# A two-layer decoder on eight cores: two loads swap queues, the first feed-forward's silu stays in PSUM, and loads, fills and a cross-attention tail move

## The chip, the cores and the metric

The kernel runs on the eight cores of one Trainium2 chip. Each core computes one of the eight batch rows of the input by itself; the cores exchange nothing. The time is device microseconds of the slowest core.

On a core, TensorE (PE) multiplies matrices, VectorE (DVE), ScalarE (ACT) and GpSimd (POOL) do elementwise work, and SyncE (SP) issues most DMAs. PE writes to PSUM, eight banks of 128 x 512 floats; weights and most tiles lie in SBUF.

## The reference

Two layers, each a self-attention, a cross-attention over a context of 361 rows of 192, and a mixture of experts, each behind a LayerNorm and added to x. A core has 100 rows of 256.

```python
x = x + attn0(ln(x))    # 16 heads of 16, no mask, no output matrix
x = x + xattn0(ln(x), ctx, mask)   # 16 heads of 16, Wq Wk Wv Wo
x = x + ffn0(ln(x))     # sigmoid router, top 4 of 16 experts (2 of 4 groups),
                        # experts of width 64, a shared expert of width 512
x = x + attn1(ln(x))    # 16 heads, causal, biases, Wo
x = x + xattn1(ln(x), ctx)         # one head of 256, biases
x = x + ffn1(ln(x))     # softmax router, top 2 of 8 experts of width 704

# ffn0, combine[s, e] is 0 for experts that are not chosen:
shared = (silu(xf @ shared_gate_w.T) * (xf @ shared_up_w.T)) @ shared_down_w.T
h = silu(einsum('sc,ech->esh', xf, gate_w)) * einsum('sc,ech->esh', xf, up_w)
ffn0 = shared + einsum('esh,ehc->sc', h * combine.T[:, :, None], down_w)
```

## The kernel before

The program of each engine is written out by hand, instruction after instruction, and the engines meet by semaphores; nothing else orders the work. Every feed-forward computes all experts and weighs them with `comb`, which is zero for those not chosen.

*LayerNorm* (six, numbered 0 to 5): DVE takes mean and variance of x and adds epsilon (`veps`), POOL raises it to the power -1/2 (`rstd`, L342), DVE makes `xn` (L664), PE transposes it (L1000), ACT and DVE copy it out as `xh` and `xl`. So POOL stands in the chain of each LayerNorm, at the place in its order where `inverse_deviation(n)` is written.

*Split weights.* A float32 weight is split in a rounded part `w_rounded` (ACT, L451; two pieces by POOL) and what is left, `w_rest = w_raw - w_rounded` (POOL, L367; a few pieces by DVE, L680), and a product takes three passes (L1218 to L1220). The weights of the first feed-forward come in three chunks of 1,536 KB with six pieces each (chunk 0 is the shared expert, chunks 1 and 2 are eight experts each), those of the second in 16 chunks of three pieces. SP issues these loads with `load_chunk`.

*The first feed-forward* (`feed_forward(0)` on PE, ACT and DVE). PE makes gate and up of a chunk in two PSUM banks (`gate_up`), ACT takes the silu of gate into `sg` (L546), and DVE makes `hidden` (`gated`): for chunk 0 in one product, `sg` times up (L913); for chunks 1 and 2 first `tw = sg * comb` (L916) and then `tw` times up (L922). PE transposes `hidden` (`turn`, L1248), ACT copies the rounded part (`hiddenTh`, L555), DVE the rest (`hiddenTl`, `turned_rest`, L938), and PE multiplies with the down weights (L1218 to L1220). At the end DVE adds to x (L964). The gate of chunk c lies in bank 0, 2 or 7, its up in bank 1, 3 or 4.

*Around it.* The first cross-attention ends at DVE's x add L835. Then come, on PE, the context keys of the second layer (L1015, eight passes), LayerNorm 2 and the feed-forward. PE, ACT and POOL wait there for one semaphore, `ld.l1`, that counts twelve loads of the second layer; POOL needs the router matrices `rT` of them, which it splits (L399, L401), PE needs `wkvx`. Keys of the first cross-attention are stacked by eight small DMAs from SBUF to SBUF (`kS`, L307), which SP issues when the keys are there.

*Fills.* `keep_warm(n, bank)` (L995) makes PE multiply a zero tile n times; the products are never read.

Queues: SP's and ACT's DMA issues are each in program order. ACT issues `wqkv0` (768 KB), `ident` (64 KB), `hmask` and `causal`; SP issues everything else. Ahead of the first chunk lie x (100 KB), ctx (271 KB), wkv0 (384 KB), wq0 and wo0 (512 KB each), mask (35 KB) on SP's, with hmask (6 KB) and causal (39 KB) on ACT's.

## Time and profile before

| | |
|---|---|
| median of three runs | 163.67 us (163.43 to 164.48) |
| profiled execution | 163.8 us, of which 162.0 are the span of core 5, the slowest core |
| spans of the cores 0 to 7 | 159.6, 157.7, 160.8, 155.8, 157.4, 162.0, 160.9, 157.1 us |
| busy on core 5 | PE 140.8 us (87%), POOL 106.1 (65%), ACT 94.5 (58%), DVE 92.8 (57%) |
| moved by DMA on core 5 | 27.84 MB, mean 172 GB/s |

The time of an execution is the span of its slowest core and 1.8 us around it. Times in the timeline are microseconds from the first instruction of that core. A row of the timeline can hold several instructions of one kind (x4), and its busy time is then that of all of them from the start of the first to the end of the last. Matmuls are pipelined, so that those of PE overlap; the step from one start to the next is what they cost.

### The profile page before, as it was taken

The page shows a single profiled execution, that of the slowest core. Times are in us where ns is not written, and L with a number is a line of the kernel's source. Part 1 is how long each engine was busy: PE and PEld are TensorE (multiplying, and loading weights), DVE is VectorE, ACT ScalarE, POOL GpSimd, SP SyncE. Part 2 cuts the span into 40 slices and gives each one's busy share as a digit, 9 for nine tenths or more (in the row PEclk, how much of TensorE's full clock was granted, in tenths as well). Part 3 has the DMA queues.
Part 4 walks back from the last instruction along what each step waited for, and adds up shares of the span by engine and source line. Part 5 has one row for each costly group of instructions (what it writes and reads, how often), then busy time and mean ns, then how long its engine had stood idle before and what let it go on. Part 6 is the DMA issues. An engine that isn't in the chain of part 4 may idle for free.

```text
span 162.0 us, 2715 instructions; the slowest of 8 cores (155.8 to 162.0 us)
## 1 busy us (share of the span) xinstructions
PE 140.8 (87%) x938; PEld 112.6 (69%) x938; DVE 92.8 (57%) x231; ACT 94.5 (58%) x204; POOL 106.1 (65%) x100
## 2 busy tenths in 40 slices
PE   7199999989947998069999997899999899999992
PEld 2086786667724675069477654479999899989992
DVE  0436646998751279996667152553525478686331
ACT  2013775799970796046796457344347696895230
POOL 1306138899326999900699958199908999999900
PEclk9999999999996899758999999999999999999999
DMA  4899983368938999103990000000289999920000
GB/s 105 232 276 217 332 277 113 88 203 251 326 124 266 320 316 362 55 0 95 352 376 8 0 0 0 0 4 0 74 296 365 324 293 342 346 107 0 0 4 25
DMA packets 6429, 27.84 MB, mean 172 GB/s; under 512 B 1692, under 2 KB 3024, under 8 KB 4496
## 3 DMA queue, kind: packets, MB, share of 16 engines
q1 hardware_dynamic: 5874, 26.77, 51.0%
q10 hardware_dynamic: 542, 0.90, 2.1%
q8 instruction: 8, 0.13, 0.3%
q14 instruction: 5, 0.04, 0.1%
HBM read 26.82 MB, written 0.10 MB: 166 GB/s over the span
## 4 chain that ended last, share of the span: by engine, by line
PE 50%; DMA 23%; DVE 9%; SPq 8%; ACT 5%; issue 2%; POOL 0%; ACTq 0%; DVEq 0%
DMA w_raw<-ffn_in 9%; PE ps L1218 8%; PE ps L1219 8%; PE ps L1220 8%; DMA bvx<-bvx_in 6%; DVE tw L916 5%; DMA ident<-ident_in 4%; DMA kS<-kTl 4%; SPq L312 3%; PE ps L1042 3%; PE ps L1010 3%; PE ps L1015 3%; PE ps L1248 2%; SPq L307 2%; PE ps L1057 2%
## 5 line engine op out<-in xcount | busy, mean ns | idle before, releaser
L367 POOL TENSOR_TENSOR w_rest<-w_raw,w_rounded 128x512 fp32r<-128x512 f32 (+2 forms) x55 | 88.3, 1642 | 12.6 <-ACT w_rounded L451 12.4
L451 ACT ACTIVATE w_rounded<-w_raw 128x704 fp32r<-128x704 f32 (+2 forms) x64 | 44.6, 745 | 6.2 <-DMA w_raw<-ffn_in 6.1
L1218 PE MATMUL ps<-w_rounded,xh 128*100 128x352 f32 (+1 forms) x76 | 25.6, 336 | 0.0
L1219 PE MATMUL ps<-w_rest,xh 128*100 128x352 f32 (+1 forms) x76 | 25.4, 334 | 0.0
L1220 PE MATMUL ps<-w_rounded,xl 128*100 128x352 f32 (+1 forms) x76 | 25.3, 333 | 0.0
L1218 PE MATMUL ps<-w_rounded,hiddenTh 128*100 128x256 f32 x56 | 17.5, 312 | 0.8 <-DVE hiddenTl L938 0.8
L928 DVE SCALAR_TENSOR_TENSOR hidden<-sg,comb,ps 100x352 f32<-100x352 f32 x16 | 9.2, 578 | 13.7 <-PE ps L1220 9.8
L342 POOL TENSOR_TENSOR rstd<-veps,mhalf 100x1 f32<-100x1 f32 x6 | 3.3, 554 | 20.0 <-DVE veps L654 20.0
L1219 PE MATMUL ps<-w_rest,hiddenTh 128*100 128x256 f32 x56 | 16.3, 291 | 0.0
L1220 PE MATMUL ps<-w_rounded,hiddenTl 128*100 128x256 f32 x56 | 16.2, 289 | 0.0
L555 ACT ACTIVATE hiddenTh<-ps 128x300 fp32r<-128x300 f32 (+2 forms) x19 | 7.8, 410 | 13.3 <-PE ps L1248 13.3
L938 DVE TENSOR_TENSOR hiddenTl<-ps,hiddenTh 128x300 fp32r<-128x300 f32 (+2 forms) x19 | 8.8, 463 | 9.9 <-ACT hiddenTh L555 9.5
L680 DVE TENSOR_TENSOR w_rest<-w_raw,w_rounded 128x704 fp32r<-128x704 f32 (+1 forms) x11 | 14.2, 1301 | 0.0
L546 ACT ACTIVATE sg<-ps 100x352 f32<-100x352 f32 (+1 forms) x19 | 9.2, 482 | 8.6 <-PE ps L1220 8.6
L1248 PE MATMUL ps<-ident,hidden 100*128 100x100 f32 x56 | 8.6, 265 | 5.8 <-DVE hidden L922 5.8
L1220 PEld LDWEIGHTS ps<-w_rounded,xl 128*100 128x100 f32 x76 | 12.5, 164 | 0.8
L1219 PEld LDWEIGHTS ps<-w_rest,xh 128*100 128x100 f32 x76 | 12.5, 164 | 0.7
L1218 PEld LDWEIGHTS ps<-w_rounded,xh 128*100 128x100 f32 x76 | 12.5, 164 | 0.7
L995 PE MATMUL ps<-idle 128*128 128x512 bf16 x33 | 11.2, 455 | 1.2 <-DVE idle L746 1.2
L1248 PEld LDWEIGHTS ps<-ident,hidden 100*128 100x128 f32 x56 | 7.3, 151 | 6.7 <-DVE hidden L922 6.2
L1218 PEld LDWEIGHTS ps<-w_rounded,hiddenTh 128*100 128x100 f32 x56 | 9.7, 174 | 1.4 <-DVE hiddenTl L938 1.4
L521 ACT ACTIVATE pX<-pX,mx 100x361 f32<-100x361 f32 x16 | 9.5, 600 | 0.5 <-DVE mx L777 0.5
(181 smaller groups left out, 271.9 us busy)
## 6 DMA issues: line engine op xcount, KB each, us to landing
w_raw<-ffn_in SPq DMA_DIRECT2D x12, 1088.0 KB, 7.0
w_raw<-ffn_in SPq DMA_DIRECT2D x3, 1536.0 KB, 17.2
w_raw<-ffn_in SPq DMA_DIRECT2D x4, 960.0 KB, 7.2
wqkv<-wqkv_in ACTq DMA_DIRECT2D x1, 768.0 KB, 7.4
wqkv<-wqkv_in SPq DMA_DIRECT2D x1, 768.0 KB
wq<-wq_in SPq DMA_DIRECT2D x1, 512.0 KB
wo<-wo_in SPq DMA_DIRECT2D x1, 512.0 KB
wkv<-wkv_in SPq DMA_DIRECT2D x1, 384.0 KB, 9.7
```

The source lines that it names most:

```text
L367: pool.tensor_tensor(rest[f][s][:, cols], raw[f][s][:, cols], rounded[f][s][:, cols].bitcast(F32), ALU.subtract).then_inc(weights[f].rest_ ...
L451: act.activation(rounded[f][s][:, cols], raw[f][s][:, cols], ACT.Copy).then_inc(weights[f].rounded, 1)
L521: act.activation(pX[:, h % RING, 0:S], pX[:, h % RING, 0:S], ACT.Exp, scale=-1.0, bias=mx[:, h:h + 1], accum_out=sm[:, h:h + 1]).then_inc( ...
L546: act.activation(sg[c % len(sg)][:, 0:F.W], ps[0:T, gate_bank(f, c), 0:F.W], ACT.Silu).then_inc(q.silu, 1)
L680: dve.tensor_tensor(rest[1][s][:, cols], raw[1][s][:, cols], rounded[1][s][:, cols].bitcast(F32), ALU.subtract) \
L928: dve.scalar_tensor_tensor(h, sg[c % len(sg)][:, 0:F.W], comb[:, e:e + 1], up, ALU.mult, ALU.mult) \
L938: dve.tensor_tensor(hiddenTl[c % 2][:, 0:n, :], ps[:, turned_bank(f, c), 0:n * T].rearrange("p (b t) -> p b t", b=n), hiddenTh[c % 2][:, 0 ...
L995: pe.matmul(ps[:, bank, :], idle[:, 0:128], idle[:], start=True, stop=True)
L1218: pe.matmul(out, lh, rh, start=start, stop=False)
L1219: pe.matmul(out, lh, rl, start=False, stop=False)
L1220: return pe.matmul(out, ll, rh, start=False, stop=stop)
L1248: last = pe.transpose(ps[:, turned_bank(f, c), T * j:T * j + T], hidden[:, 128 * b:128 * b + 128], ident[0:T, 0:T])
```

## The change

1. `wqkv0` goes from ACT's queue to SP's, second behind x; `ident` is now first on ACT's.
2. The fills ahead of LayerNorm 0 go from 8 to 13; two fills in the first self-attention and three in the second go away.
3. SP issues chunk 1 of the first feed-forward between the two stackings of keys, in place of ahead of both. The twelve loads of the second layer are counted on three semaphores: `ld.r` (routers, `bqk1`, `cb0`), `ld.xkv` (`bqkx`, `wkvx`) and `ld.l1` (the other six). The first two sets are issued ahead of chunk 2. Each engine waits for the set that it needs.
4. POOL's order: two `w_rest` pieces go from behind `rstd` of LayerNorm 2 to ahead of it.
5. For chunks 1 and 2 of the first feed-forward, ACT writes silu over gate in PSUM, and DVE reads it there for `tw`.
6. In the first cross-attention, the order of the last turned reciprocal (DVE) and of the output projections (PE) changes.
7. The three semaphores of LayerNorm's statistics become one, `ln.moments`.

```diff
@@ sync
             sp.dma_start(x[:], x_in).then_inc(ld.x, 16)
+            sp.dma_start(wqkv0[:], wqkv0_in).then_inc(ld.w0, 16)
...
-            for c in range(FFN[0].chunks - 1):
-                load_chunk(0, c)
-
+            load_chunk(0, 0)
...
+                if m == 0:
+                    load_chunk(0, 1)
+            for dst, src in ((rT[0], r0_in), (rT[1], r1_in), (bqk1, bqk1_in)):
+                sp.dma_start(dst[:], src).then_inc(ld.r, 16)
...
@@ pool
-            pool.wait_ge(ld.l1, 16 * L1_LOADS)
+            pool.wait_ge(ld.r, 16 * R_LOADS)
...
+            rests(0, own[0][9:11])
             inverse_deviation(2)
-            rests(0, own[0][9:])
+            rests(0, own[0][11:])
...
+            pool.wait_ge(ld.l1, 16 * L1_LOADS)
             pool.wait_ge(ln.norm, 4 * KD)
@@ scalar
-            act.dma_start(wqkv0[:], wqkv0_in).then_inc(ld.w0, 16)
             act.dma_start(ident[:], ident_in).then_inc(ld.ident, 16)
...
-                    act.activation(sg[c % len(sg)][:, 0:F.W], ps[0:T, gate_bank(f, c), 0:F.W], ACT.Silu).then_inc(q.silu, 1)
+                    gate = ps[0:T, gate_bank(f, c), 0:F.W]
+                    act.activation(gate if f == 0 and c > 0 else sg[c % len(sg)][:, 0:F.W], gate, ACT.Silu).then_inc(q.silu, 1)
...
-            act.wait_ge(ld.l1, 16 * L1_LOADS)
+            act.wait_ge(ld.xkv, 16 * XKV_LOADS)
@@ vector
+                if h == H - 3:
+                    x0_turned_reciprocal(g - 1)
...
-                if h % HG == 2 and h > HG:
+                if h % HG == 2 and HG < h < H - 2:
...
-                                          sg[c % len(sg)][:].rearrange("p (e r) -> p e r", e=n_e),
+                                          ps[0:T, gate_bank(f, c), 0:F.W].rearrange("p (e r) -> p e r", e=n_e),
...
@@ tensor
-            keep_warm(8, 0)
+            keep_warm(13, 0)
...
-            self_attention(0, [lambda: x0_keys(0, 0), lambda: x0_keys(0, 1), lambda: keep_warm(1, 3), lambda: keep_warm(1, 3)])
+            self_attention(0, [lambda: x0_keys(0, 0), lambda: x0_keys(0, 1), lambda: None, lambda: None])
...
+                if h == H - 2:
+                    x0_project(0)
...
-                if h in (H - 3, H - 2):
-                    x0_project(h - (H - 3))
+            x0_project(1)
...
-            pe.wait_ge(ld.l1, 16 * L1_LOADS)
+            pe.wait_ge(ld.xkv, 16 * XKV_LOADS)
...
-            self_attention(1, [lambda: None, lambda: keep_warm(1, 1), lambda: keep_warm(1, 1), lambda: keep_warm(1, 1)])
+            self_attention(1, [lambda: None, lambda: None, lambda: None, lambda: None])
```

DVE in the first feed-forward, before; `tw_65` and `tw_66` are the two buffers of `tw`, `w_rest_75` a piece of the second feed-forward's weights:

```order
L857 TENSOR_SCALAR comb<-ps,total 100x16 [waits r0_seq]
L916 TENSOR_TENSOR tw_66<-sg_63,comb 100x512 [waits f0_silu,r0_comb]
L922 TENSOR_TENSOR hidden<-tw_66,ps 100x512 [waits f0_u_mm,f0_tw]
L938 TENSOR_TENSOR hiddenTl_69<-ps,hiddenTh_67 128x400 [waits f0_hT]
L916 TENSOR_TENSOR tw_65<-sg_64,comb 100x512 [waits f0_silu]
L922 TENSOR_TENSOR hidden<-tw_65,ps 100x512 [waits f0_u_mm,f0_tw]
L938 TENSOR_TENSOR hiddenTl_70<-ps,hiddenTh_68 128x400 [waits f0_hT]
L680 TENSOR_TENSOR w_rest_75<-w_raw_72,w_rounded_78 128x704 [waits w1_rounded]
L938 TENSOR_TENSOR hiddenTl_69<-ps,hiddenTh_67 128x400 [waits f0_down,f0_hT]
```

and after:

```order
L866 TENSOR_SCALAR comb<-ps,total 100x16 [waits r0_seq]
L926 TENSOR_TENSOR tw_66<-ps,comb 100x512 [waits f0_silu,r0_comb]
L932 TENSOR_TENSOR hidden<-tw_66,ps 100x512 [waits f0_u_mm,f0_tw]
L948 TENSOR_TENSOR hiddenTl_69<-ps,hiddenTh_67 128x400 [waits f0_hT]
L926 TENSOR_TENSOR tw_65<-ps,comb 100x512 [waits f0_silu]
L932 TENSOR_TENSOR hidden<-tw_65,ps 100x512 [waits f0_u_mm,f0_tw]
L948 TENSOR_TENSOR hiddenTl_70<-ps,hiddenTh_68 128x400 [waits f0_hT]
L687 TENSOR_TENSOR w_rest_75<-w_raw_72,w_rounded_78 128x704 [waits w1_rounded]
L948 TENSOR_TENSOR hiddenTl_69<-ps,hiddenTh_67 128x400 [waits f0_down,f0_hT]
```

The order is the same; the two `tw` (L916, now L926) read `ps` in place of `sg`. Lines behind the change stand some lines later.

POOL from the end of its pieces in the first cross-attention to those of the second feed-forward, before:

```order
L367 TENSOR_TENSOR w_rest_74<-w_raw_71,w_rounded_77 128x512 [waits w0_rounded]
L399 CAST rhl<-rT 128x2x16 [waits ld_l1]
L401 TENSOR_TENSOR rhl<-rT,rhl 128x2x16 [waits r0_split]
L399 CAST rhl<-rT 128x2x8
L401 TENSOR_TENSOR rhl<-rT,rhl 128x2x8 [waits r1_split]
L403 TENSOR_SCALAR bqk<-bqk 128x2
L342 TENSOR_TENSOR rstd<-veps,mhalf 100x1 [waits ln_var]
L367 TENSOR_TENSOR w_rest_74<-w_raw_71,w_rounded_77 128x512 [waits w0_rounded] x9
L367 TENSOR_TENSOR w_rest_75<-w_raw_72,w_rounded_78 128x704 [waits w1_rounded] x2
```

and after:

```order
L372 TENSOR_TENSOR w_rest_74<-w_raw_71,w_rounded_77 128x512 [waits w0_rounded]
L404 CAST rhl<-rT 128x2x16 [waits ld_r]
L406 TENSOR_TENSOR rhl<-rT,rhl 128x2x16 [waits r0_split]
L404 CAST rhl<-rT 128x2x8
L406 TENSOR_TENSOR rhl<-rT,rhl 128x2x8 [waits r1_split]
L408 TENSOR_SCALAR bqk<-bqk 128x2
L372 TENSOR_TENSOR w_rest_74<-w_raw_71,w_rounded_77 128x512 [waits w0_rounded] x2
L347 TENSOR_TENSOR rstd<-veps,mhalf 100x1 [waits ln_moments]
L372 TENSOR_TENSOR w_rest_74<-w_raw_71,w_rounded_77 128x512 [waits w0_rounded] x7
L372 TENSOR_TENSOR w_rest_75<-w_raw_72,w_rounded_78 128x704 [waits w1_rounded] x2
```

The split of the routers waits for four loads (`ld_r`) in place of twelve, and two of the nine `w_rest` pieces stand ahead of `rstd`.

SP from the first chunk to the last load of the second layer, before (rows of one kind between those shown are left out):

```order
L283 DMA x<-x_in 100x256
L284 DMA ctx<-ctx_in 96x2x361
...
L294 DMA w_raw_71<-ffn_in 128x3072 x2
L307 DMA kS<-kTh 64x362 [waits x0_kl,x0_kh]
...
L307 DMA kS<-kTh 64x362 [waits x0_stacked,x0_kl,x0_kh]
...
L294 DMA w_raw_71<-ffn_in 128x3072
L312 DMA rT<-r_in 128x32
L312 DMA rT<-r_in 128x16
...
L312 DMA wkvx<-wkvx_in 96x1024
...
L315 DMA bvx<-bvx_in 100x256
L294 DMA w_raw_72<-ffn_in 128x1920 [waits x_done]
```

and after:

```order
L283 DMA x<-x_in 100x256
L284 DMA wqkv_81<-wqkv_in 128x1536
L285 DMA ctx<-ctx_in 96x2x361
...
L295 DMA w_raw_71<-ffn_in 128x3072
L306 DMA kS<-kTh 64x362 [waits x0_kl,x0_kh]
...
L295 DMA w_raw_71<-ffn_in 128x3072
L306 DMA kS<-kTh 64x362 [waits x0_stacked,x0_kl,x0_kh]
...
L310 DMA rT<-r_in 128x32
...
L313 DMA wkvx<-wkvx_in 96x1024
L295 DMA w_raw_71<-ffn_in 128x3072
L317 DMA wqkv<-wqkv_in 128x1536
```

`wqkv` is second on the queue, one chunk in place of two stands ahead of the first stacking, and the router matrices and `wkvx` come ahead of the third chunk.

## Rows read from the trace of the kernel before

**Rows 1.** The cores: span from first to last instruction, mean granted TensorE clock.

```profile
core 1: 157.7 us, clock 0.968
...
core 5: 162.0 us, clock 0.968
```

**Rows 2.** Timeline, core 5, DVE: start us, us, engine, line, operation [idle before, releaser].

```profile
46.56 0.42 DVE L835 TENSOR_TENSOR x<-x,ps 100x256 f32<-100x256 f32 x1 [0.77 <-PE ps L1184]
...
58.77 0.69 DVE L913 TENSOR_TENSOR hidden<-sg,ps 100x512 f32<-100x512 f32 x1 [0.80 <-ACT sg L546]
...
61.15 8.20 DVE L916 TENSOR_TENSOR tw<-sg,comb 100x512 f32<-100x512 f32 x1 [0.17 <-ACT sg L546]
...
70.47 0.68 DVE L916 TENSOR_TENSOR tw<-sg,comb 100x512 f32<-100x512 f32 x1
...
77.09 0.42 DVE L964 TENSOR_TENSOR x<-x,ps 100x256 f32<-100x256 f32 x1
```

**Rows 3.** Timeline, core 5, POOL, before and in the first feed-forward.

```profile
44.20 1.28 POOL L367 TENSOR_TENSOR w_rest<-w_raw,w_rounded 128x512 fp32r<-128x512 f32 x1 [2.83 <-ACT w_rounded L451]
49.74 0.21 POOL L399 CAST rhl<-rT 128x32 fp32r<-128x32 f32 x1 [4.26 <-DMA bvx<-bvx_in]
...
51.41 17.39 POOL L367 TENSOR_TENSOR w_rest<-w_raw,w_rounded 128x512 fp32r<-128x512 f32 x13
```

**Rows 4.** Timeline, core 5, PE, the same stretch.

```profile
49.73 4.39 PE L1015 MATMUL ps<-ctx,wkvx 96*128 96x361 f32 x8 [3.21 <-DMA bvx<-bvx_in]
...
74.38 0.28 PE L1218 MATMUL ps<-w_rounded,hiddenTh 128*100 128x256 f32 x1
...
74.73 0.28 PE L1218 MATMUL ps<-w_rounded,hiddenTh 128*100 128x256 f32 x1
```

**Rows 5.** Timeline, core 1, PE and DVE, the same stretch.

```profile
44.71 2.59 PE L1015 MATMUL ps<-ctx,wkvx 96*128 96x361 f32 x8
44.91 0.42 DVE L835 TENSOR_TENSOR x<-x,ps 100x256 f32<-100x256 f32 x1 [0.77 <-PE ps L1184]
...
47.30 0.56 PE L1000 MATMUL ps<-ident,xn 100*128 100x100 f32 x2
...
48.85 0.24 PE L1211 MATMUL ps<-rhl,xl 128*100 128x32 f32 x1
...
54.53 0.51 PE L1248 MATMUL ps<-ident,hidden 100*128 100x100 f32 x4
...
55.19 9.55 DVE L916 TENSOR_TENSOR tw<-sg,comb 100x512 f32<-100x512 f32 x1 [0.17 <-ACT sg L546]
...
72.34 0.42 DVE L964 TENSOR_TENSOR x<-x,ps 100x256 f32<-100x256 f32 x1
```

**Rows 6.** One line, L680, core 5: duration in ns (min/median/max), first and last start.

```profile
L680 DVE TENSOR_TENSOR w_rest<-w_raw,w_rounded x11: 880/952/2246, 72.3 to 145.6; 128x704 fp32r<-128x704 f32 x10, 128x768 fp32r<-128x768 f32 x1
```

**Rows 7.** Timeline, core 5, PE: the opening, and two later stages.

```profile
1.19 3.59 PE L995 MATMUL ps<-idle 128*128 128x512 bf16 x8 [1.19 <-DVE idle L746]
8.46 0.59 PE L1000 MATMUL ps<-ident,xn 100*128 100x100 f32 x2 [3.67 <-DMA ident<-ident_in]
...
9.70 3.27 PE L1010 MATMUL ps<-xnT,wqkv 128*128 128x100 f32 x16
...
25.59 0.56 PE L1000 MATMUL ps<-ident,xn 100*128 100x100 f32 x2 [0.33 <-DVE xn L664]
...
80.43 2.00 PE L1010 MATMUL ps<-xnT,wqkv 128*128 128x100 f32 x16
...
105.58 0.56 PE L1000 MATMUL ps<-ident,xn 100*128 100x100 f32 x2 [0.81 <-DVE xn L664]
```

**Rows 8.** Timeline, core 5, ACT: its first rounding of weights.

```profile
21.84 2.19 ACT L451 ACTIVATE w_rounded<-w_raw 128x512 fp32r<-128x512 f32 x4 [0.58 <-DMA w_raw<-ffn_in]
```

**Rows 9.** The page, core 5: GB/s moved in 40 slices of 4.05 us.

```profile
GB/s 105 232 276 217 332 277 113 88 203 251 326 124 266 320 316 362 55 0 95 352 376 8 0 0 0 0 4 0 74 296 365 324 293 342 346 107 0 0 4 25
```

**Rows 10.** The chain that ended last, core 5, second self-attention: start us, us, what.

```profile
88.06 0.22 PE ps L995
```

More of the change, by code:

```diff
@@ L212, in decoder @@
         centred, mv = ps[0:T, 5, 0:D], ps[0:T, 5, 510:512]
-        ld = sems("ld", "x ident hmask const w0 kv0 x0 l1")
+        ld = sems("ld", "x ident hmask const w0 kv0 x0 r xkv l1")
         f_in = [stack.enter_context(nc.semaphore(f"f_in{c}")) for c in range(2 * FFN[1].per_region)]
-        ln = sems("ln", "stat aggr var centred rstd norm turned xT_act xT_dve")
+        ln = sems("ln", "moments centred rstd norm turned xT_act xT_dve")
         x_done = sems("x", "done").done
@@ L229, in decoder @@
         result = sems("out", "stored")
-        L1_LOADS = 12
+        R_LOADS, XKV_LOADS, L1_LOADS = 4, 2, 6
         PIECES = (6, 3)
@@ L307, in _ @@
                     sp.dma_start(kS[dst, g, :].bitcast(F32), src[rows, m, :].bitcast(F32)).then_inc(x0.stacked, 16)
-            load_chunk(0, FFN[0].chunks - 1)
-            l1 = [(rT[0], r0_in), (rT[1], r1_in), (bqkx, bqkx_in), (wkvx, wkvx_in), (wqkv1, wqkv1_in), (bqk1, bqk1_in),
-                  (wo1, wo1_in), (wqxT, wqxT_in)]
+                if m == 0:
+                    load_chunk(0, 1)
+            for dst, src in ((rT[0], r0_in), (rT[1], r1_in), (bqk1, bqk1_in)):
+                sp.dma_start(dst[:], src).then_inc(ld.r, 16)
+            sp.dma_start(cb0[:], cb0_in.partition_broadcast(T)).then_inc(ld.r, 16)
+            for dst, src in ((bqkx, bqkx_in), (wkvx, wkvx_in)):
+                sp.dma_start(dst[:], src).then_inc(ld.xkv, 16)
+            load_chunk(0, 2)
+            l1 = [(wqkv1, wqkv1_in), (wo1, wo1_in), (wqxT, wqxT_in)]
             for dst, src in l1:
                 sp.dma_start(dst[:], src).then_inc(ld.l1, 16)
-            rows = [(cb0, cb0_in), (bv1, bv1_in), (bo1, bo1_in), (bvx, bvx_in)]
+            rows = [(bv1, bv1_in), (bo1, bo1_in), (bvx, bvx_in)]
             for dst, src in rows:
@@ L340, in inverse_deviation @@
             def inverse_deviation(n):
-                pool.wait_ge(ln.var, n + 1)
+                pool.wait_ge(ln.moments, 3 * n + 3)
                 pool.tensor_tensor(rstd[:], veps[:], mhalf[:], ALU.pow).then_inc(ln.rstd, 1)
@@ L649, in layer_norm @@
                     dve.wait_ge(x_done, n)
-                dve.bn_stats(stats[:], x[:]).then_inc(ln.stat, 1)
-                dve.wait_ge(ln.stat, n + 1)
-                dve.bn_aggr(mv, stats[:]).then_inc(ln.aggr, 1)
-                dve.wait_ge(ln.aggr, n + 1)
-                dve.tensor_scalar(veps[:], mv[:, 1:2], EPS, None, ALU.add).then_inc(ln.var, 1)
+                dve.bn_stats(stats[:], x[:]).then_inc(ln.moments, 1)
+                dve.wait_ge(ln.moments, 3 * n + 1)
+                dve.bn_aggr(mv, stats[:]).then_inc(ln.moments, 1)
+                dve.wait_ge(ln.moments, 3 * n + 2)
+                dve.tensor_scalar(veps[:], mv[:, 1:2], EPS, None, ALU.add).then_inc(ln.moments, 1)
                 for k in range(KD):
@@ L860, in router @@
                 dve.wait_ge(pool_made.marks, 6)
+                dve.wait_ge(ld.r, 16 * R_LOADS)
                 if f == 0:
@@ L970, in _ @@
             layer_norm(3)
+            dve.wait_ge(ld.l1, 16 * L1_LOADS)
             self_attention(1)
@@ L1279, in _ @@
             feed_forward(0)
+            pe.wait_ge(ld.l1, 16 * L1_LOADS)
             def query_keys(m, bank):
```

## The prediction

> **What bounds the kernel now.** I read the page's busy shares first: TensorE is busy 87% of the span, so the question is where it stands still. Then the cores: core 5 is the last of eight with 162.0 us, core 1 one of the early ones with 157.7 [rows 1], so a saving counts only if the late cores get it. Then the timeline of core 5, stage by stage, and the same places on core 1.
>
> The largest hole is in the first feed-forward. DVE's `tw = sg * comb` takes 8.20 us on core 5, and its twin of the same shape 0.68 us [rows 2]; on core 1 it takes 9.55 us [rows 5]. Both operands lie in SBUF. While it stands there, POOL runs an unbroken series of 13 `w_rest` pieces, 17.39 us from 51.41, so to 68.80 [rows 3], and `tw` ends 0.55 us after that. The product a little earlier, which takes `sg` times a PSUM operand, takes 0.69 us in the middle of that series [rows 2]. So it is the second SBUF operand that makes DVE stand behind POOL. TensorE's next transposes need the `hidden` that comes of it, and it stands still.
>
> The second hole is only on late cores: PE's context keys and POOL's router split both wait for one semaphore of twelve loads, of which `bvx` lands last; PE is idle 3.21 us and POOL 4.26 us on core 5 [rows 3, 4]. On core 1 the keys start 0.2 us before x is done, and wait for nothing [rows 5].
>
> The third is the opening: the first transposes stand 3.67 us for `ident`, which is queued behind the 768 KB of `wqkv0`, and the 16 passes of the first products then take 3.27 us where 16 of the same shape take 2.00 us later [rows 7].
>
> **The change part by part.** The sum is made on core 5 against its own execution: 163.8 us, span 162.0, so 1.8 us around it; that execution is 0.1 us above the median.
>
> *First feed-forward and the loads before it.* On core 5 the stage runs from L835 (46.56) to L964 (77.09), 30.53 us [rows 2]; on core 1 from 44.91 to 72.34, 27.43 us [rows 5]. I set x's end (46.98) to zero and run it again. POOL: its last rest before the router split ends at 45.48, which is -1.50; split, bias scale and `rstd` together take 51.41-49.74 = 1.67 us, so +0.2 [rows 3]; the two pieces that the change puts ahead of `rstd` add 17.39/13 = 1.34 us each, so `rstd` is there at +2.9 and the transposes stand at +3.2. On core 1 they stand at 47.30, which is +1.97 [rows 5]: early cores lose 1.2 us here, while core 5, whose keys alone begin at +2.75 [rows 4], wins. PE's eight key passes (2.59 us on core 1 [rows 5]) end before that and hide nothing.
>
> From the transposes to the first turn of `hidden` core 1 needs 54.53-47.30 = 7.23 us, and to `tw` 7.89 [rows 5]. So turn(0) at +10.4, `tw` at +11.1, and with 0.68 and 0.69 for the two products chunk 1's `hidden` at +12.5. turn(0) takes 0.51. The third gate_up is half of the two that core 1 does between 49.09 and 54.53 [rows 5], 2.7 us, to +13.6; turn(1) 0.5; down(0), 12 passes of 0.12 [rows 4], to +15.6; turn(2) 0.5; down(1) to +17.5. down(2) needs the rest of the third turned chunk, and in DVE's order one `w_rest` of 0.88 us stands ahead of it, with two SBUF operands like `tw`. It comes up near +15.5, while POOL is still in its series: 11 pieces after `rstd` end near +17.6. So this is what is late next. The 11 pieces of this kind on DVE took 0.88 to 2.25 us, though most of them met a busy POOL [rows 6]: one running POOL piece and no more. By that, DVE's rest is done by +17.8 at worst, down(2) ends between +19.1 and +19.9. If it behaves as `tw` did, it waits to +17.6 and down(2) ends at +20.6. From L835 to L964 (add 0.42) that is 19.5 to 21.0 us; I take 19.9, one piece, because that is this very instruction's row. Core 5: 30.53-19.9 = -10.6 us (-9.5 to -11.0). Core 1: -7.5 us.
>
> The Trainium skill (SBUF, Who interferes with whom) says that whichever of the two starts first has the shared pair of ports for the whole instruction and the other fully blocks. By that rule `tw` would have waited out the one POOL piece that ran, some 1.3 us; the trace has it behind six [rows 2, 3], so here the rule gives the direction and the row the length, and 19.9 is the rule's case, 21.0 the row's.
>
> The silu itself costs nothing new: ACT writes PSUM in place of SBUF, and DVE's `tw` then has the operand kinds of the 0.69 us row [rows 2]. Two more edits have one answer each: SP now issues nine of its small loads ahead of chunk 2 and the rest behind it, all of it while DVE and ACT are in cross attention; the three LayerNorm semaphores become one with the same waits.
>
> *The opening.* `ident` is now first on its queue and wqkv0 second on SP's. x, which landed before `ident` did, is no later without 768 KB beside it. PE's 13 filling products last between 1.19+13x0.45 = 7.0 us at the rate of the 8 in the row and 5.9 if the last five run at the 0.22 of [rows 10]. So transposes at 6.1 to 7.1 in place of 8.46, first products 0.9 to 1.2 later, at 7.0 to 8.3 in place of 9.70, and if the clock is up by then 1.3 us less for them. Two filling products of 0.22 us go in this attention. That is up to -2.7-1.3-0.4 = -4.4 us at the next LayerNorm's transposes (25.59). But ACT rounds four pieces of chunk 0 before it can round the second keys: on core 5 it waits 0.58 us for the chunk [rows 8], and from its start to the transposes lie 25.59-21.84 = 3.75 us. Chunk 0 and what is queued ahead are 4.33 MB by their sizes; core 5 had moved (105+232+276+217) x 4.05 us = 3.36 MB after four slices, and at 332 GB/s reaches 4.33 at 19.1 [rows 9]; before, a part of chunk 1 moved with it, now chunk 1 is issued only after the first stacking. So the transposes come at 19.1+3.75 = 22.9 at the earliest that these bytes allow: -2.7 us (0 if chunk 0 lands as before, -4.4 if both limits fall). The second stacking now lies behind chunk 1; its user is the ninth head's scores, over 6 us after the first head's, which covers it. If that cover were gone, the price would be chunk 1's 1.57 MB at 332 GB/s, 4.7 us.
>
> *The rest.* Cross attention's tail keeps PE's instructions and moves one projection of 0.3 us from before the last turns to behind them: 0, bounds -0.2 and +0.3. Three filling products of 0.22 us go from the second self-attention's chain [rows 10]: -0.6 us, 0 if exp or the evacuations are late next. Everything after L964 took 162.0-77.09 = 84.9 us and hangs on x alone: POOL's series of 13 ended 8.3 us before L964, and still ends ahead of it, so nothing else changes.
>
> Sum on core 5: 162.0-10.6-2.7-0.6 = 148.1. On core 1, with 2 us for its opening: 157.7-7.5-2-0.6 = 147.6. The cores draw together, and the slowest of eight is at least the later of these; with 0.1 for that and 1.8 around, 150.0 us.
>
> **The rivals.**
> 1. *The stall moves* to DVE's `w_rest` as a whole, behind POOL's series. For it: the 8.20 us row. Against: the 0.88 to 2.25 us row. Core 5's stage 21.0: 151.1 us.
> 2. *Chunk 0 sets the opening* and lands no earlier. For it: ACT's wait for that chunk. Against: 0.7 MB of chunk 1 no longer ahead of its end. No gain there: 152.7 us.
> 3. *The change doesn't do what it says*: `tw` still stands behind POOL, through `comb` or through PSUM. Against it: the 0.69 us row amid the series. `tw` then ends at +18.2, and core 1's 72.34-64.74 = 7.6 us follow: the stage takes 26.2 us, 156.3 us.
> 4. *Slower: TensorE's clock.* Five filling products go, and the PE gaps of the self-attentions reopen. If the granted clock then falls to 1.2 GHz from the second self-attention's products to the second feed-forward's transposes (105.58-80.43 = 25.2 us [rows 7], mostly PE), matmuls there cost twice. It decides once more than 13.8 us of PE work runs at the lower level; all 20 us of it would give 170 us. Against: only gaps of tenths of a microsecond reopen, while the standstills of 3 us and more go.
>
> **How the numbers follow.** Forecast 0.53, rivals 0.22, 0.15, 0.08 and 0.02. The forecast's time is 150.0 us. The range reaches down to the best of each bound, 163.8-11.0-4.4-0.7 = 147.7, with half a microsecond for core-to-core spread, 147.2, and up to the two misses of rivals 1 and 2 together, 153.9; it leaves out rivals 3 and 4. One per cent, 1.6 us, is about what a measurement of this kernel can tell from no change. Every case but the last is faster by far more: faster 0.95, same 0.02, slower 0.03.
>
> **What would show it.** Both `tw` of the first feed-forward near 0.7 us; L835 to L964 near 20 us on all cores; PE's keys with no DMA ahead of them; DVE's `w_rest` ahead of the third turned chunk at 0.9 to 2.3 us (more is rival 1); first transposes of LayerNorm 1 near 22.9 on late cores, and whether ACT's wait for chunk 0 stands before them. It is wrong if `tw` is still several microseconds, or if the cores' ends stay spread as before.

## Result and profile after

The changed kernel takes 158.40 us (median; 156.50 to 161.59) against 163.67 before: ratio 0.956, 95% interval 0.950 to 0.962. The forecast was 150.0 us, 147.2 to 153.9: the direction was right, and about half of the gain is missing. The ratio goes by executions in which neither die ran below the other (156.50 and 156.74 us here); the profiled one, 159.13 us, is not among them, so what is said of its clock is confirmed below in profiles that are.

The cores, for [rows 1]:

```profile
core 1: 150.8 us, clock 0.989
...
core 4: 157.3 us, clock 0.967
core 5: 154.8 us, clock 0.966
```

Core 5 gained 7.2 us, core 1 6.9, and core 4, which took 157.4 us before, nothing; it is now the slowest. The timeline of DVE on core 5, for [rows 2]:

```profile
49.61 0.42 DVE L844 TENSOR_TENSOR x<-x,ps 100x256 f32<-100x256 f32 x1 [0.77 <-PE ps L1195]
...
61.69 0.69 DVE L926 TENSOR_TENSOR tw<-ps,comb 100x512 f32<-100x512 f32 x1 [0.18 <-ACT ps L553]
...
63.50 0.68 DVE L926 TENSOR_TENSOR tw<-ps,comb 100x512 f32<-100x512 f32 x1
...
65.31 2.58 DVE L687 TENSOR_TENSOR w_rest<-w_raw,w_rounded 128x704 fp32r<-128x704 f32 x1
...
70.11 0.42 DVE L974 TENSOR_TENSOR x<-x,ps 100x256 f32<-100x256 f32 x1
```

Both `tw` are short, and from x add to x add it is 20.50 us in place of 30.53. What is late next is DVE's `w_rest`: 2.58 us, to 67.89. POOL's series beside it, for [rows 3], ends at 67.14, and PE waits for what stands behind that `w_rest`, for [rows 4]:

```profile
52.13 15.01 POOL L372 TENSOR_TENSOR w_rest<-w_raw,w_rounded 128x512 fp32r<-128x512 f32 x11
```

```profile
68.43 0.36 PE L1230 MATMUL ps<-w_rounded,hiddenTh 128*100 128x256 f32 x1 [1.32 <-DVE hiddenTl L948]
```

The opening, for [rows 7], PE of core 5 and then of core 4:

```profile
9.47 2.26 PE L1021 MATMUL ps<-xnT,wqkv 128*128 128x100 f32 x16 [3.19 <-DMA wqkv<-wqkv_in]
```

```profile
25.88 0.69 PE L1011 MATMUL ps<-ident,xn 100*128 100x100 f32 x2 [4.15 <-DVE xn L671]
...
27.25 3.58 PE L1021 MATMUL ps<-xnT,wq 128*128 128x100 f32 x16
```

On core 5 the wait for `ident` (3.67 us before) has become one of 3.19 for `wqkv0`. On core 4 x of the first self-attention is done 2.6 us earlier than before (19.90 in place of 22.48), but LayerNorm 1 comes 1.25 us later, since ACT stands for chunk 0 until 22.45, for [rows 8]:

```profile
22.45 2.19 ACT L457 ACTIVATE w_rounded<-w_raw 128x512 fp32r<-128x512 f32 x4 [4.70 <-DMA w_raw<-ffn_in]
```

Then 16 products take 3.58 us that take 2.00 elsewhere. The view by stretches of core 4 tells why (after the busy times of five engines: granted clock, DMA share, GB/s):

```profile
20.00:24.00 4.00, 1.72 (x8) 1.17 (x7) 1.24 (x5) 1.55 (x3) 0.84 (x1) 1.00 0.98 309
24.00:28.00 4.00, 2.12 (x8) 1.81 (x9) 1.31 (x4) 2.32 (x7) 3.41 (x4) 0.53 0.51 178
28.00:32.00 4.00, 4.00 (x21) 3.73 (x20) 2.37 (x6) 1.51 (x6) 2.04 (x3) 0.62 0.40 75
```

PE stood still from 20 to 26 for most of the time, and then runs at 1.2 GHz (0.5) into the cross-attention.

Core 5 is another case. Chunk 0 landed there at 18.6 us, and ACT began on it at 21.15 without a wait. PE is busy in the whole of both stretches here, and the clock falls all the same; the eight products that make values of the context then take 3.34 us (first the view by stretches and PE after the change, then PE before):

```profile
20.00:24.00 4.00, 4.00 (x26) 3.42 (x26) 1.50 (x4) 2.83 (x6) 1.27 (x1) 0.66 0.42 95
24.00:28.00 4.00, 4.00 (x10) 2.92 (x9) 2.39 (x9) 0.86 (x2) 3.00 (x3) 0.50 0.99 342
```

```profile
25.21 3.34 PE L1031 MATMUL ps<-wkv,ctx 96*128 96x256 f32 x8
```

```profile
23.37 1.89 PE L1020 MATMUL ps<-wkv,ctx 96*128 96x256 f32 x8
```

By stage, before and after (starts of PE's transposes of LayerNorm 1, of DVE's x adds L835/L844 and L964/L974, and the span):

| core | LayerNorm 1 | to the x add | feed-forward | rest | span |
|---|---|---|---|---|---|
| 1 | 23.96, 24.02 | 20.95, 21.21 | 27.43, 20.50 | 85.36, 85.07 | -6.9 |
| 4 | 24.63, 25.88 | 20.95, 23.17 | 27.89, 21.17 | 83.93, 87.08 | -0.1 |
| 5 | 25.59, 28.39 | 20.97, 21.22 | 30.53, 20.50 | 84.91, 84.69 | -7.2 |

The feed-forward gives all of the gain. On these cores LayerNorm 1 comes up to 2.8 us later, and where the clock falls a stage takes 1 to 2.2 us more. In the execution of 156.50 us the core with a mean clock of 0.999 (core 3) took 148.4 us, and one with 0.967 (core 4) 154.7; the clock is not all, as core 1, at 0.998, took 151.2.

One core before and after is not a clean comparison of the opening, though. In each pair of neighbouring cores (0 and 1, 2 and 3, and so on) chunk 0 landed on one at 17.4 to 19.1 us and on the other at 21.4 to 22.4, before the change as after it, and which one is early is not fixed: core 4 was the early one before (18.4) and the late one after (22.4), core 5 the other way round (21.8, then 18.6). Over the eight cores LayerNorm 1 starts at 24.9 us on average before, at 25.5 after, and at 25.4 and 25.6 in `opening_back` and `psum_alone` below, which have the old opening. That is within what one execution differs from the next, so up to LayerNorm 1 the new opening gains nothing, and costs nothing that these profiles can tell.

### The profile page after: what moved, and what is told of

It reads as the page before. It is cut to its first block, busy times and chain, and to the rows that moved or that the text cites. A ratio compares the mean times of both kernels' runs of the same rounds, so it can differ in the third digit from the quotient of the medians.

```text
span 157.3 us, 2718 instructions; the slowest of 8 cores (150.8 to 157.3 us)
## 1 busy us (share of the span) xinstructions
PE 141.1 (90%) x938; PEld 112.7 (72%) x938; DVE 87.5 (56%) x231; ACT 94.4 (60%) x204; POOL 106.2 (68%) x100
## 4 chain that ended last, share of the span: by engine, by line
PE 54%; DMA 20%; ACT 7%; DVE 6%; issue 5%; POOL 4%; SPq 2%; DVEq 0%; ACTq 0%
DMA w_raw<-ffn_in 20%; PE ps L1230 10%; PE ps L1231 9%; PE ps L1232 9%; PE ps L1021 3%; ACT pX L527 3%; POOL w_rest L372 2%; PE ps L1298 2%; PE ps L1260 2%; ACT w_rounded L457 2%; PE ps L1068 2%; PE ps L1053 2%; PE ps L1011 1%; DVE hiddenTl L948 1%; PE ps L1167 1%
## 5 line engine op out<-in xcount | busy, mean ns | idle before, releaser
L1230 PE MATMUL ps<-w_rounded,xh 128*100 128x352 f32 (+1 forms) x76 | 25.6, 336 | 0.0
L1231 PE MATMUL ps<-w_rest,xh 128*100 128x352 f32 (+1 forms) x76 | 25.4, 334 | 0.0
L687 DVE TENSOR_TENSOR w_rest<-w_raw,w_rounded 128x704 fp32r<-128x704 f32 (+1 forms) x11 | 15.1, 1382 | 0.1
L1232 PEld LDWEIGHTS ps<-w_rounded,xl 128*100 128x100 f32 x76 | 12.5, 164 | 0.8
L1231 PEld LDWEIGHTS ps<-w_rest,xh 128*100 128x100 f32 x76 | 12.5, 164 | 0.7
L1230 PEld LDWEIGHTS ps<-w_rounded,xh 128*100 128x100 f32 x76 | 12.5, 164 | 0.7
L553 ACT ACTIVATE sg<-ps 100x352 f32<-100x352 f32 (+1 forms) x17 | 8.0, 468 | 7.5 <-PE ps L1232 7.4
L1231 PEld LDWEIGHTS ps<-w_rest,hiddenTh 128*100 128x100 f32 x56 | 9.5, 170 | 0.0
L1232 PEld LDWEIGHTS ps<-w_rounded,hiddenTl 128*100 128x100 f32 x56 | 9.5, 169 | 0.0
```

Of the source, the lines that this page charges most:

```text
L553: act.activation(gate if f == 0 and c > 0 else sg[c % len(sg)][:, 0:F.W], gate, ACT.Silu).then_inc(q.silu, 1)
L687: dve.tensor_tensor(rest[1][s][:, cols], raw[1][s][:, cols], rounded[1][s][:, cols].bitcast(F32), ALU.subtract) \
L1230: pe.matmul(out, lh, rh, start=start, stop=False)
L1231: pe.matmul(out, lh, rl, start=False, stop=False)
L1232: return pe.matmul(out, ll, rh, start=False, stop=stop)
```

## Experiments

Ratios are to the kernel before on the same chip, and runs on different chips are compared by them. "Stage" is from the cross-attention's x add to the feed-forward's.

**The operand by itself, both ways.** `psum_alone` is the kernel before with this edit, `silu_back` the changed kernel without it:

```diff
-                    act.activation(sg[c % len(sg)][:, 0:F.W], ps[0:T, gate_bank(f, c), 0:F.W], ACT.Silu)...
+                    gate = ps[0:T, gate_bank(f, c), 0:F.W]
+                    act.activation(gate if f == 0 and c > 0 else sg[c % len(sg)][:, 0:F.W], gate, ACT.Silu)...
...
-                                          sg[c % len(sg)][:].rearrange("p (e r) -> p e r", e=n_e),
+                                          ps[0:T, gate_bank(f, c), 0:F.W].rearrange("p (e r) -> p e r", e=n_e),
```

> The kernel before with the silu of chunks 1 and 2 in PSUM and nothing else. If the second SBUF operand was what made tw stand: both tw at 0.69 us, and the next late thing is DVE's w_rest ahead of the third turned chunk, which waits for the end of POOL's series (about 21.8 us after the x add on core 5, so the stage from L835 to L964 goes from 30.5 to about 24.5 us there and from 27.4 to about 21.7 on core 1): 157.7 us, 156.5 to 159. If the loads' semaphores and POOL's order carry the gain of the feed-forward, tw or what follows still stands and the time is 162 to 164 us.

> The changed kernel with the silu of chunks 1 and 2 in SBUF again. If the operand is the cause, the first tw stands until POOL's series ends, some 18 us after the x add, the stage from L844 to L974 is about 26 us in place of 20.5, and the time is 164 us (162 to 166), no better than before. If POOL's order and the split semaphores carry the gain, tw is short or the stage stays under 23 us and the time under 161 us.

Measured: 159.56 us, ratio 0.973 (0.964 to 0.982), slower than I expected, and 164.04 us, ratio 1.001 (0.995 to 1.007), as expected. DVE and POOL on core 1 of `psum_alone`:

```profile
60.11 0.69 DVE L917 TENSOR_TENSOR tw<-ps,comb 100x512 f32<-100x512 f32 x1 [0.16 <-ACT ps L547]
...
63.92 3.99 DVE L681 TENSOR_TENSOR w_rest<-w_raw,w_rounded 128x704 fp32r<-128x704 f32 x1
```

```profile
49.73 17.43 POOL L367 TENSOR_TENSOR w_rest<-w_raw,w_rounded 128x512 fp32r<-128x512 f32 x13
```

and of `silu_back`:

```profile
61.96 5.38 DVE L925 TENSOR_TENSOR tw<-sg,comb 100x512 f32<-100x512 f32 x1 [0.17 <-ACT sg L552]
```

```profile
51.87 14.92 POOL L372 TENSOR_TENSOR w_rest<-w_raw,w_rounded 128x512 fp32r<-128x512 f32 x11
```

The first DVE instruction with two SBUF operands that meets the series stands until its end (67.16 and 66.79), and ends 0.75 and 0.55 us behind it. In `psum_alone` that is no longer `tw` but `w_rest`. The stages are 22.8 to 23.7 and 25.6 to 26.5 us. So the operand is the cause, and without it the rest of the change gains no time. With it the rest does gain: the stage is 20.5 us in the changed kernel, where POOL's series ends 17.5 us after the x add (core 5) and not 19.3 (core 1 of `psum_alone`).

**DVE's rest behind the third turned chunk** (`rest_later`).

```diff
                     turned_rest(1)
-                    for c, j in DVE_STAGE2[:1]:
-                        weight_rest(c, j)
                     turned_rest(2)
-                    for c, j in DVE_STAGE2[1:]:
+                    for c, j in DVE_STAGE2:
```

> The changed kernel with DVE's three w_rest pieces all behind the third turned chunk. If the stall has moved to the w_rest ahead of it, TensorE's wait of 1.3 to 1.8 us ahead of the last down products goes, the stage from L844 to L974 becomes 19.0 to 19.4 us in place of 20.5, and the time falls by 1.2 us to 157.2. If the wait is for something else, the stage stays at 20.5.

The stage becomes 19.87 us on six cores, 0.6 less and not the 1.1 to 1.5 that I expected; the time itself spread too far for a ratio (157.81 to 161.95 us). On core 1 the first of the three rests still waits for POOL, and the x add, on the same engine, stands right behind them:

```profile
61.54 3.29 DVE L687 TENSOR_TENSOR w_rest<-w_raw,w_rounded 128x704 fp32r<-128x704 f32 x3
...
64.75 0.41 DVE L972 TENSOR_TENSOR x<-x,ps 100x256 f32<-100x256 f32 x1
```

PE had ended its last product at 63.34, so the rests set the end of the stage there, and the 0.6 us are less than the stall costs.

**The opening of before** (`opening_back`: `wqkv0` first on ACT's queue, 8 fills, two fills in the first self-attention, chunks 0 and 1 ahead of the stackings).

> The changed kernel with the opening of before: wqkv0 first on ACT's queue, 8 fills, two fills in the first self-attention, chunks 0 and 1 ahead of the stackings. Theory A, the missing gain lies in the opening (chunk 0 lands no earlier, TensorE stands still, its clock falls to 1.2 GHz into the cross-attention): x add of the cross-attention at 44.7 to 47.3 us on the eight cores as before, in place of 45.7 to 50.0; 21.4 us from LayerNorm 1 to it on all cores, in place of 21.6 to 23.8; the time 155 us, 153.5 to 156.5. Theory B, the opening costs nothing and the feed-forward is what gives too little: 158.4 us within 1%.

156.86 us, ratio 0.958 (0.950 to 0.966): no slower than with the new opening, which so neither gains nor costs time. The x adds are done at 46.0 to 48.2 us on seven cores and at 49.7 on core 7, in place of 45.7 to 50.0. Core 7 is the one where PE stood 3.13 us ahead of LayerNorm 1: 24.1 us from there to the end of the x add, where the others need 21.8.

**Which load is late** (`ident_on_sp`, `wo0_later`).

```diff
-            sp.dma_start(wqkv0[:], wqkv0_in).then_inc(ld.w0, 16)
+            sp.dma_start(ident[:], ident_in).then_inc(ld.ident, 16)
...
-            act.dma_start(ident[:], ident_in).then_inc(ld.ident, 16)
+            act.dma_start(wqkv0[:], wqkv0_in).then_inc(ld.w0, 16)
```

```diff
-            for dst, src in ((wq0, wq0_in), (wo0, wo0_in)):
-                sp.dma_start(dst[:], src).then_inc(ld.x0, 16)
+            sp.dma_start(wq0[:], wq0_in).then_inc(ld.x0, 16)
...
             load_chunk(0, 0)
+            sp.dma_start(wo0[:], wo0_in).then_inc(ld.o0, 16)
```

> The changed kernel with wqkv0 first on ACT's queue again, but ident second on SP's behind x, so that both are early. If the place on the queue is what delays wqkv0: it lands at 5.8 to 8.1 us as before, in place of 7.0 to 9.4, and TensorE's wait of 1.3 to 3.2 us ahead of the first products shrinks to under 1 us on all cores. Theory A (chunk 0 sets LayerNorm 1): that only lengthens ACT's wait for chunk 0, LayerNorm 1 stays at 24 to 26 us, and the time at 158 us within 1%. Theory B (the late wqkv0 is what costs): LayerNorm 1 comes 1.5 to 2.5 us earlier and the time is 156 us or less.

> The changed kernel with the 512 KB of wo0 behind chunk 0 and on a semaphore of its own. Theory A (chunk 0 sets LayerNorm 1): 512 KB less ahead of chunk 0's end, at some 250 GB/s 2 us: it lands at 17 to 20.5 us in place of 18.4 to 22.4; ACT's wait of 4 to 5 us on the cores that wait goes to 2 to 3, their LayerNorm 1 comes 1.5 to 2 us earlier, and the time falls by 1 to 2 us to 157. Theory B (something else): LayerNorm 1 stays where it is.

`ident_on_sp` lets `wqkv0` land at 5.9 to 9.1 us in place of 7.0 to 9.4: 156.70 us, ratio 0.959 (0.955 to 0.963), no better than the change. `wo0_later` lets chunk 0 land at 17.3 to 20.2 in place of 18.4 to 22.4, and LayerNorm 1 starts at 23.4 to 25.4 on seven cores, so chunk 0 did set it. The time is 157.80 us, 0.970 (0.965 to 0.975), no gain. In the profiled execution (158.94 us) the last core is core 3, which waited for `wqkv0` until 11.4 and ran at 1.2 GHz from 10.2 to 17.0:

```profile
11.56 3.71 PE L1021 MATMUL ps<-xnT,wqkv 128*128 128x100 f32 x16 [4.04 <-DMA wqkv<-wqkv_in]
```

What held up the other executions is not shown.

**Chunk 0 out of LayerNorm 1's way** (`keys_first`).

```diff
-            round_weights(0, 4)
             rounded_keys(1)
...
             turned_x(1)
-            round_weights(0, 1)
+            round_weights(0, 5)
...
-            rests(0, own[0][:1])
             inverse_deviation(1)
-            rests(0, own[0][1:3])
+            rests(0, own[0][:3])
```

> The changed kernel with the four roundings of chunk 0 (ACT) moved from ahead of the second keys to behind LayerNorm 1's copy of x, and POOL's first w_rest from ahead of rstd of LayerNorm 1 to behind it. Theory A: LayerNorm 1 waits for chunk 0 no more, its transposes start 2.2 us after the first x add on every core (22 to 26 us), TensorE's standstill of 4 us ahead of them goes, and with it the clock of 1.2 GHz into the cross-attention; the rounding then stands ahead of the queries' copies and takes back up to 2 us; x add of the cross-attention at 44.5 to 48 us in place of 45.7 to 50.0, the time 156 us. Theory B (clock and LayerNorm 1 hang on something else): the same 23.5 us from LayerNorm 1 to the x add on some cores and 158 us.

158.58 us, 0.965 (0.960 to 0.970). PE of core 4:

```profile
23.86 0.56 PE L1007 MATMUL ps<-ident,xn 100*128 100x100 f32 x2 [0.33 <-DVE xn L667]
...
29.16 0.59 PE L1146 MATMUL ps<-kS,qmh 128*100 128x362 f32 x1 [1.83 <-DVE qml L771]
```

On six cores LayerNorm 1 comes without a wait, 2.15 us after x, but the way from there to the end of the x add is 23.7 to 25.0 us, and 23.7 also on the two cores whose clock stayed up: the rounding takes back what the wait gave. A wait moved, none removed.

**Fills.** `gap_filled` adds `keep_warm(12, 2)` ahead of LayerNorm 1, `fills_attn1` gives back the three fills of the second self-attention, `fills_both` those of both.

> The changed kernel with 12 fills (2.6 us at full clock) on TensorE ahead of LayerNorm 1's transposes, in a bank that is free there. On cores that stand 3 us or more at that place the fills cost nothing. If the standstill is what makes the clock fall: no stretch at 1.2 GHz from LayerNorm 1 to the first scores, 21.7 us from LayerNorm 1 to the x add on all cores in place of 21.6 to 23.8. If it falls for another reason: 23.5 us on some cores as before. Cores that do not stand there lose up to 2.6 us, so the time by itself is 157 to 160 us.

> The changed kernel with the three fills in the second self-attention again. If they hold the clock there: no stretch at 1.2 GHz between 76 and 92 us on any core (the changed kernel has one on two of eight cores, other variants without these fills on four or five), the second half of the way from the feed-forward's x add to LayerNorm 4 takes 19.46 us on all cores as before, in place of 19.06 with the clock up and 20.1 to 20.8 with it down, and the slowest core and so the time gain up to 1 us: 157.5. If the clock falls there for what happened earlier, some cores stay at 20 us or more with the fills, and the time is the same or 0.4 us longer.

> The changed kernel with the fills of both self-attentions again (two and three) and nothing else. If removing the fills is what lets the clock fall, even with the waits of the opening left: under half of the stretches at 1.2 GHz between 16 and 32 us, none between 76 and 92 us, and the time 156.5 us. If the waits for wqkv0 and chunk 0 are what lets it fall, the stretches between 16 and 32 us stay on most cores and the time stays within 1% of 158.4.

`gap_filled`: 21.6 to 21.8 us from LayerNorm 1 to the end of the x add on all cores, so the fills held the clock from there on (ahead of them it still fell on three cores, between 19 and 26 us); PE of core 4:

```profile
26.50 2.54 PE L1006 MATMUL ps<-idle 128*128 128x512 bf16 x11
...
28.87 0.34 PE L1011 MATMUL ps<-ident,xn 100*128 100x100 f32 x2
...
29.66 2.00 PE L1021 MATMUL ps<-xnT,wq 128*128 128x100 f32 x16
```

They delay LayerNorm 1 (24.5 to 28.9 us), and no gain is seen (157.93 to 162.78 us, too far apart for a ratio). `fills_attn1` takes 158.17 us, 0.965 (0.960 to 0.970), `fills_both` 157.35, 0.959 (0.955 to 0.964): neither gains over the change, where I had expected about 1 and 2 us. What they do is seen when in each profile the cores are counted that have a stretch of 4 us with a granted clock under 0.8:

| | 16 to 24 us | 76 to 92 us |
|---|---|---|
| fills in that self-attention | 0 of 72 cores (9 profiles) | 0 of 72 (9 profiles) |
| no fills in it | 33 of 80 (10 profiles) | 36 of 80 (10 profiles) |

The nineteen profiles are those of before, of the change and of all runs here. A stretch in the second self-attention makes the way from the feed-forward's x add to LayerNorm 4 mostly 20.1 to 20.8 us in place of 19.06; with the three fills it is mostly 19.46. Core 1 of the changed kernel has the first kind: it stood 1.31 us for `wqkv0` and nowhere longer, and between 20 and 24 its clock is 0.62.

The two windows hold the later part of each self-attention, and there the fills decide. Elsewhere they don't: in the same count 22 of the 72 cores with fills and 20 of the 80 without have a stretch between 64 and 76 us, about the end of the feed-forward, and of the 72 cores with the first two fills 6 have one between 24 and 36 us, where the waits for chunk 0 lie.

**The moves together.** `three_moves` is `ident_on_sp`, `wo0_later` and `rest_later` in one; `three_moves_fills` adds the fills of both self-attentions; `old_opening_moves` is the opening of before with `wo0` between the chunks, `rest_later` and the three fills.

> The changed kernel with the three moves that each took a wait away: wqkv0 on ACT's queue and ident on SP's, wo0 behind chunk 0, DVE's w_rest behind the third turned chunk. By the sums of the single runs: feed-forward 19.9 us in place of 20.5, chunk 0 at 20 us at the latest, wqkv0 at 9 us at the latest. Theory A, the clock decides by then: a core at full clock needs about 147.5 us, but the slowest of eight still has a stretch or two at 1.2 GHz at 1 to 2.4 us each; 154.5 us, 153 to 157. Theory B, the waits alone decide: 151 us or less.

> The three moves, and the fills of both self-attentions as before (two and three, 0.2 us each, about 0.8 us in all). If fills inside the attentions hold the clock, the share of cores with a stretch at 1.2 GHz between 16 and 30 us and between 76 and 92 us falls, and the slowest core gains more than the 0.8 us that the fills cost: 153.5 us. If not: 155.3 us, 0.8 over the three moves.

> The opening of before (wqkv0 and ident on ACT's queue, 8 fills, two fills in the first self-attention, chunks 0 and 1 ahead of the stackings) with wo0 between the two chunks, and DVE's w_rest behind the third turned chunk and the three fills of the second self-attention. The single runs say: 156.9 for this opening, less 0.6 for the w_rest, less 1 to 2 where chunk 0 sets LayerNorm 1, plus or minus 0.5 for the fills: 155 us, 153.5 to 156.5. If the new queues and fills of the opening are worth something by themselves, it is over 1 us slower than the three moves with fills.

155.17 us, 0.950 (0.945 to 0.955); 154.97 us, 0.945 (0.941 to 0.950); 156.33 us, 0.953 (0.948 to 0.958). The three moves are at 0.950 and the change at 0.956, with intervals that overlap; the slowest core in the executions of `three_moves` still has a mean clock of 0.945 to 0.967. With the fills the time of the slowest core is hardly less, but the mean of the 48 core spans falls by 1.2 us (151.35 to 150.18). The old opening is 1.4 us slower than `three_moves_fills`, which is barely clear of the spread.

**The tail** (`tail_back`, `moves_fills_tail`): the old order of cross-attention's end, in the changed kernel and in `three_moves_fills`; `moves_fills_tail18` has 18 fills ahead of LayerNorm 0 in place of 13.

```diff
-                if h == H - 3:
-                    x0_turned_reciprocal(g - 1)
...
-                if h == H - 2:
-                    x0_project(0)
...
+                if h in (H - 3, H - 2):
+                    x0_project(h - (H - 3))
-            x0_project(1)
```

> The changed kernel with the tail of the first cross-attention in its old order (both early projections and the turned reciprocal ahead of the last turns). If the new order costs what the traces show of the last transposes to the x add on an undisturbed core (3.6 us in place of 3.1): the way from LayerNorm 1 to the x add is 21.2 us in place of 21.65 on undisturbed cores, and the time falls by 0.4 us at most, which the spread of the slowest core may hide: 158 us. If it costs nothing, 21.65 stays.

> The three moves with the fills of both self-attentions, and the old tail of the cross-attention: 0.4 us under the run of before without it, 154.5 us (153.5 to 155.5); 155 if the tail makes no difference.

> The same with 18 fills in place of 13 ahead of LayerNorm 0, so that TensorE stands still less for the first loads. If the standstill there is what lets the clock fall between 8 and 16 us on late cores (0.50 to 0.77 on three cores of the three moves): no such stretch, and 1 us less on those cores; 154 us. If not, or if the five fills (1.1 us) delay the early cores as much as they help: 154.5 to 155.5.

With the old tail x is done 0.46 us earlier after LayerNorm 1 (21.18 and 21.36 us, where they were 21.65 and 21.83) and the stage is 0.48 us longer (20.98): POOL's two pieces ahead of `rstd` set LayerNorm 2, not x. `tail_back` takes 159.34 us, 0.972 (0.966 to 0.978), no better than the change. The other two take 154.00 us, 0.939 (0.934 to 0.944), and 153.44 us, 0.935 (0.929 to 0.942), the best of all; as their intervals overlap each other's and that of `three_moves_fills`, what the tail or the five fills give by themselves is not shown. The cores of the last, and the clock on its page:

```profile
core 0: 149.5 us, clock 1.000
core 1: 149.5 us, clock 0.989
core 2: 147.9 us, clock 1.000
core 3: 149.5 us, clock 1.000
core 4: 148.7 us, clock 0.997
core 5: 151.2 us, clock 0.989
core 6: 148.9 us, clock 1.000
core 7: 150.3 us, clock 1.000
```

```profile
PEclk9999999999999599999999999999999999999999
```

One stretch on two cores is left, about 48 us.

**POOL's two pieces** (`all_moves`: the best run with them behind `rstd` again).

```diff
-            rests(0, own[0][9:11])
             inverse_deviation(2)
-            rests(0, own[0][11:])
+            rests(0, own[0][9:])
```

> The best run so far (three moves, fills of both self-attentions, old tail, 18 fills ahead) with POOL's two w_rest pieces behind rstd of LayerNorm 2 again, as before the change. If these two pieces (2.5 us) are what LayerNorm 2 waits for, its transposes come 1.1 us earlier after the x add (1.95 us in place of 3.05), the stage to L974 takes 19.2 us in place of 20.35, and the time is 152.3 us. If the pieces are then missed by TensorE or the DVE piece waits longer, the stage stays above 20 us and the time at 153.4.

155.81 us, 0.950 (0.947 to 0.954), some 2.4 us slower, and slower than either case that I expected. LayerNorm 2 does come 1.1 us earlier, but the stage is 21.7 us in place of 20.4. POOL and DVE of core 5:

```profile
57.46 6.25 POOL L372 TENSOR_TENSOR w_rest<-w_raw,w_rounded 128x704 fp32r<-128x704 f32 x4
...
61.19 4.95 DVE L686 TENSOR_TENSOR w_rest<-w_raw,w_rounded 128x704 fp32r<-128x704 f32 x3
...
66.06 0.41 DVE L969 TENSOR_TENSOR x<-x,ps 100x256 f32<-100x256 f32 x1
```

POOL's series now ends at 63.71, and DVE's rests, which stand behind it, hold up the x add on the same engine. Behind that stall the clock falls on six of the eight cores (68.6 to 73.7 us), and from x to LayerNorm 4 they take 20.8 to 21.2 us in place of 19.45, with the three fills in that stage.

## Why the prediction was wrong

*Right.* The first hole and its cause, shown from both sides; the stage on core 5 was forecast 10.6 us shorter and is 10.0, on core 1 7.5 and is 6.9. The keys wait for no DMA any more.

*Too small: DVE's `w_rest`.* I took it to stand behind one POOL piece, by the row of the second feed-forward [rows 6]. In the changed kernel it stood 2.2 to 3.2 us, to the end of the series: rival 1's mechanism. The stage is 20.5 us, 0.6 over my 19.9 and short of rival 1's 21.0, because LayerNorm 2's transposes came 2.6 us after x and not the 3.2 of my sum.

*The step that failed first: the opening, -2.7 us.* On core 5 it became +2.8, which is 5.5 of the 6.7 us by which that core's span of 154.8 lies over my 148.1; on core 4 it became +1.25. I priced what `ident` gains by the swap, and nothing for `wqkv0`, which landed at 5.8 to 8.1 us before and now lands at 7.0 to 9.4: core 5's first products start at 9.47, and not at 7.0 to 8.3. Chunk 0 I had land at 19.1 us, from a sum of bytes at the page's rate. On core 5 it landed at 18.6, but that was luck, as core 5 was the early one of its pair this time; over the eight cores it landed at 18.4 to 22.4 us (17.4 to 22.3 before). That is rival 2, to which I gave 0.15, on the cores that are late. It has a second price that no rival had: the time won ahead of chunk 0 became a standstill of PE of 3 to 4 us on cores 0, 3 and 4, and the clock fell in it. Core 5 had chunk 0 in time and lost mostly by the clock: from the first scores to x it took 12.5 us in place of 10.6, and from x to LayerNorm 1 4.35 in place of 2.15, some 4 of the 5.5 us.

*The step that failed most: the clock.* I booked the removed fills as gains (0.4 and 0.6 us) and gave the fall of the clock 0.02, as a catastrophe of 25 us at 1.2 GHz. It came as stretches of a few microseconds, on seven of eight cores between 16 and 32 us and on core 6 between 76 and 92, each worth 1 to 2.4 us. My argument against it, that only short gaps reopen and the long standstills go, was wrong twice: the opening made new standstills, and in the self-attentions that had lost their fills the clock fell without one. Before, each of the eight cores had its stretch in or just behind the stall of the feed-forward (60 to 74 us), where part of it fell on time that TensorE stood still, and their spans follow the mean clock less (correlation -0.35 to -0.56 on four chips, 72 to 88 core spans each); over 40 core spans of the changed kernel it is -0.82, over 48 of `three_moves` -0.71.

*"The cores draw together", 0.1 us for the slowest of eight.* They end between 150.8 and 157.3 us, as far apart as before. Waits and stretches hit other cores in each execution, and the slowest has several. With the fills back, the loads in another order, DVE's rest later and the old tail, the cores end at 147.9 to 151.2 us (`moves_fills_tail18`). That is near the 148.1 that I had summed, but it is another kernel and no proof of the sum. Neither half gives it alone: `fills_both` is no faster than the change, and the slowest core of `three_moves` takes 153.0 to 154.8 us.

*Smaller terms.* The three fills of the second self-attention, which I put at 0.6 us, were worth 0.39 where the clock held (19.06 in place of 19.46). The tail, which I put at 0, costs 0.46 us at the x add and nothing behind LayerNorm 2. The two POOL pieces do delay LayerNorm 2 by 1.1 us, as I had it (1.2), and earn it back, which I had not: they shorten the series on which DVE's rest waits.

*Left open.* On core 4 the rest is 3.15 us longer, 2.6 of it in the second feed-forward, where by the waits of that core (us in total, times, longest) the weights came later, 7.4 us in place of 4.1, and so did `hiddenTl`:

```profile
ACT w_rounded L457 <- DMA w_raw<-ffn_in: 7.4, 7, 1.8
```

```profile
PE ps L1230 <- DVE hiddenTl L948: 2.4, 3, 1.1
```

Whether the cores' loads collide more now wasn't tried.

## What to carry to other kernels

Price a load's new place for every load on both queues, and ask of each microsecond won ahead of a transfer whether it only becomes a standstill. Take fills out one stage at a time, and count the cores whose granted clock then falls before you book the fills as a gain; look too whether TensorE had work there, since a low clock while it stands still costs nothing. In a program whose slowest core counts, a cause that hits only some cores in each execution still shows in the time: one core took 148.4 us in an execution of 156.50.

## What the runs showed of the hardware

DVE with two SBUF operands beside POOL's unbroken series stood to the end of the series: `tw` 5.4 to 9.6 us (before and `silu_back`), `w_rest` 2.2 to 5.6 (the change and `psum_alone`), ending 0.5 to 0.8 us after the last POOL piece. The Trainium skill (SBUF, Who interferes with whom) has the other blocked for a whole instruction; the trace agrees in the second feed-forward, where the same `w_rest` stood for about one piece (2.26 us at most on core 1 of the changed kernel), and not in the first. What tells the two places apart wasn't found.

That two or three fills of 0.2 us, in gaps of tenths of a microsecond, decide over the clock in the later part of a self-attention (the table above) was not expected either, nor that of two neighbouring cores one has its first 4.3 MB some 3 to 5 us before the other.
